# State-space phase: the products of turned rows and input columns shared by GpSimd, ScalarE and VectorE, with TensorE's small jobs in another order

### What is the reference?

```python
x_dbl = u @ x_proj_w.T                       # u: 256 rows x 256 inner channels
dt, Bm, Cm = jnp.split(x_dbl, [DT_RANK, DT_RANK + D_STATE], axis=-1)   # D_STATE = 16
delta = softplus(dt @ dt_proj_w.T + dt_proj_b)
dA  = exp(delta[..., None] * A)
dBu = delta[..., None] * Bm[:, :, None, :] * u[..., None]
h_t = dA_t * h_(t-1) + dBu_t                 # along the 256 rows
y_t = sum_n h_t[n] * C_t[n]
```

### What was edited?

The product for the even state of a pair stays on GpSimd, as one instruction with a broadcast column in place of two with a scalar. The product for the odd state goes to ScalarE (pairs 0, 2, 4, 6) or VectorE (pairs 1, 3, 5, 7), with semaphores of their own. On TensorE, `dbl_out` goes from pair 4 to 3, `pre_out` from 5 to 4, `carry` and `out` to pair 4, `turn_y` behind the first half of the convolution, and `ranks` from the end of a block to pair 0 of the next. `slots` goes from the start of a block to the end of pair 1. On ScalarE, `soft` goes ahead of the decays of pair 7, and `store` later.

```diff
@@ GpSimd: weigh(t, s, p)
-                for n in (2 * p, 2 * p + 1):
-                    for g in range(TB):
-                        ins = nc.gpsimd.tensor_scalar(wb[:, n, g, :], duT[:, g, :], bct[s][:, g, n:n + 1], None, ALU.mult)
+                for n in (2 * p,):
+                    ins = nc.gpsimd.tensor_tensor(wb[:, n, :, :], duT[:], bct[s][:, :, n:n + 1].to_broadcast([P, TB, 256]), ALU.mult)
                 ins.then_inc(S["wb_ready"], 1)
@@ ScalarE
+            def weigh(t, s, p):
+                ac.wait_ge(S["duT_ready"], t + 1)
+                ac.wait_ge(S["bct_ready"], t + 1)
+                wait(ac, S["fed"], CH * (t - 1) + 2 * p + 2)
+                n = 2 * p + 1
+                for g in range(TB):
+                    ins = nc.scalar.activation(wb[:, n, g, :], duT[:, g, :], ACT.Copy, scale=bct[s][:, g, n:n + 1])
+                ins.then_inc(S["wb_act"], 1)
...
                 duT_in(t)
+                weigh(t, s, 0)
...
                     unit(t + 1, 1 - s)
-                if t >= 2:
-                    store(t - 2)
+                weigh(t, s, 2)
                 decays(t, 2)
                 if more:
                     turn_in(t + 1)
                 decays(t, 3)
+                weigh(t, s, 4)
+                if t >= 2:
+                    store(t - 2)
                 if t >= 1:
                     yT_in(t - 1)
                 decays(t, 4)
+                weigh(t, s, 6)
                 decays(t, 5)
...
-                decays(t, 7)
                 if more:
                     soft(t + 1)
+                decays(t, 7)
@@ TensorE: feed(t, s, k)
-                pe.wait_ge(S["wb_ready"], NP * t + k // 2 + 1)
-                c = k % 2
+                c, p = k % 2, k // 2
+                pe.wait_ge(S["wb_ready"], NP * t + p + 1)
+                if p % 2 == 1:
+                    pe.wait_ge(S["wb_vec"], NP // 2 * t + p // 2 + 1)
+                else:
+                    pe.wait_ge(S["wb_act"], NP // 2 * t + p // 2 + 1)
@@ TensorE: small jobs by pair
                         skip(t, s)
+                        if t > 0 and routed(t - 1) is not None:
+                            ranks(routed(t - 1))
                     elif p == 1:
+                        if more:
+                            conv_in(t + 1, 1 - s, 0)
                         if t > 0:
                             turn_y(t - 1, min(t + 1, NB - 1))
-                        if more:
-                            conv_in(t + 1, 1 - s, 0)
                     elif p == 2:
-                        if t > 0:
-                            carry(t - 1, 1 - s)
                         if more:
                             conv_in(t + 1, 1 - s, 1)
                     elif p == 3:
                         if more:
                             res_in(t + 1, 1 - s)
-                        if t > 0:
-                            out(t - 1)
+                            dbl_out(t + 1, 1 - s)
                     elif p == 4:
                         if more:
-                            dbl_out(t + 1, 1 - s)
+                            pre_out(t + 1, 1 - s)
+                        if t > 0:
+                            carry(t - 1, 1 - s)
+                            out(t - 1)
                     elif p == 5:
-                        if more:
-                            pre_out(t + 1, 1 - s)
                         if t >= 2:
                             turn_rows(t - 2)
...
-                        if routed(t) is not None:
-                            ranks(routed(t))
@@ VectorE
+            def weigh(t, s, p):
+                ve.wait_ge(S["duT_ready"], t + 1)
+                ve.wait_ge(S["bct_ready"], t + 1)
+                wait(ve, S["fed"], CH * (t - 1) + 2 * p + 2)
+                n = 2 * p + 1
+                for g in range(TB):
+                    ins = nc.vector.tensor_scalar(wb[:, n, g, :], duT[:, g, :], bct[s][:, g, n:n + 1], None, ALU.mult)
+                ins.then_inc(S["wb_vec"], 1)
...
-                if t > 0 and routed(t - 1) is not None:
-                    slots(routed(t - 1))
+                weigh(t, s, 1)
                 for p in range(NP):
...
                         choose(routed(t))
+                    if p == 1 and t > 0 and routed(t - 1) is not None:
+                        slots(routed(t - 1))
+                    if p in (0, 2, 4):
+                        weigh(t, s, p + 3)
```

More of the change, by code:

```diff
@@ L344, in mamba @@
                  "pool_step", "pre_ready", "mag_ready", "em_ready", "lg_ready", "pos_ready",
-                 "delta_ready", "du_ready", "du_turned", "duT_ready", "wb_ready", "decayed", "fed", "scanned", "c_ready", "prodded",
+                 "delta_ready", "du_ready", "du_turned", "duT_ready", "wb_ready", "wb_act", "wb_vec", "decayed", "fed", "scanned", "c_ready", "prodded",
                  "summed", "gated", "y_turned", "yT_ready",
@@ L577, in steps_out @@
                 wait(ac, S["wb_ready"], NP * (t - 1))
+                wait(ac, S["wb_vec"], NP // 2 * (t - 1))
                 nc.scalar.activation(bct[s][:], bctP, ACT.Copy).then_inc(S["bct_ready"], 1)
@@ L613, in duT_in @@
                 wait(ac, S["wb_ready"], NP * t)
+                wait(ac, S["wb_vec"], NP // 2 * t)
                 nc.scalar.activation(duT[:], duTP, ACT.Copy).then_inc(S["duT_ready"], 1)
```

### What does the profiler show before the change?

How to read it: one execution, slowest core, us unless ns; L and a number is a source line. 1 busy time by engine, 2 the same in 40 slices (tenths; PEclk the granted TensorE clock), 3 DMA queues, 4 the chain that set the end, 5 groups by cost and what they waited for, 6 DMA issues and landing times. The chain is left out here.

```text
span 3070.6 us, 51871 instructions
## 1 busy us (share of the span) xinstructions
PE 2454.7 (80%) x17359; PEld 1894.0 (62%) x17359; DVE 1845.5 (60%) x3849; ACT 1612.6 (53%) x4523; POOL 1371.7 (45%) x1963
## 2 busy tenths in 40 slices
PE   5667676776589599998995499799999759998486
PEld 4567565665579366665663377466666447765385
DVE  4566565655422376775778834477777437766445
ACT  4565555655222277776555333587877336654111
POOL 6888899897645211110223121322221135532754
PEclk8788787887689699999997689799999879999698
DMA  8400000000166200000000400000000000000266
GB/s 347 166 1 1 1 10 6 4 10 3 55 186 193 73 1 2 2 1 7 1 1 8 67 1 1 17 1 1 1 1 1 8 17 1 1 1 16 86 189 201
DMA packets 73992, 130.00 MB, mean 42 GB/s; under 512 B 29113, under 2 KB 47361, under 8 KB 69634
## 3 DMA queue, kind: packets, MB, share of 16 engines
q1 hardware_dynamic: 62210, 103.46, 11.0%
q0 software_dynamic: 9216, 19.02, 1.7%
q10 hardware_dynamic: 2304, 4.20, 0.4%
HBM read 69.23 MB, written 57.41 MB: 41 GB/s over the span
## 5 line engine op out<-in xcount | busy, mean ns | idle before, releaser
L416 POOL TENSOR_SCALAR s_wb<-s_duT,s_bct 128x256 f32<-128x256 f32 x512 | 461.8, 921 | 9.4 <-ACT s_duT L614 8.9
L947 DVE TENSOR_TENSOR_SCAN s_state<-s_decay,s_inP 128x512 f32<-128x512 f32 x256 | 297.5, 1203 | 155.4 <-PE s_inP L689 80.1
L689 PE MATMUL s_inP<-ident,s_wb 128*128 128x128 f32 x1024 | 181.1, 311 | 118.9 <-POOL s_wb L416 90.4
L1860 ACT ACTIVATE s5a_prob<-s5a_scoreP,s5a_nmax 128x256 f32<-128x256 f32 x512 | 235.5, 481 | 23.0 <-DVE s5a_nmax L2040 21.4
L1860 ACT ACTIVATE s2s_prob<-s2s_scoreP,s2s_nmax 128x128 f32<-128x128 f32 (+1 forms) x512 | 208.2, 425 | 42.8 <-DVE s2s_nmax L2038 39.4
L607 ACT ACTIVATE s_decay<-s_delta,s_aneg 128x255 f32<-128x255 f32 x512 | 214.9, 496 | 25.7 <-POOL s_delta L435 25.5
L689 PEld LDWEIGHTS s_inP<-ident,s_wb 128*128 128x128 f32 x1024 | 141.3, 163 | 135.9 <-issue 88.4
L3621 POOL DMA_INDIRECT parts<-m_y,m_to x160 | 153.1, 957 | 133.8 <-DVE m_y L3712 108.8
L2040 DVE TENSOR_REDUCE s5a_nmax<-s5a_scoreP 128x4 f32<-128x1024 f32 x128 | 156.2, 1220 | 68.0 <-PE s5a_scoreP L1961 66.0
L956 DVE TENSOR_TENSOR s_state<-s_state,s_cP 128x512 f32<-128x512 f32 x256 | 163.2, 678 | 54.1 <-PE s_cP L701 53.1
L2038 DVE TENSOR_REDUCE s2s_nmax<-s2s_scoreP 128x2 f32<-128x256 f32 (+1 forms) x256 | 130.1, 549 | 76.6 <-PE s2s_scoreP L1956 74.4
(11 more groups left out here) (645 smaller groups left out, 6286.2 us busy)
## 6 DMA issues: line engine op xcount, KB each, us to landing
sorted<-blank SPq DMA_DIRECT2D x32, 1105.0 KB, 28.3
m_w<-in_m_w SPq DMA_DIRECT2D x40, 512.0 KB, 4.1
m_w<-in_m_w SPq DMA_DIRECT2D x40, 384.0 KB, 3.7
m_xin<-sorted SPq DMA_DIRECT2D x80, 130.0 KB, 2.7
m_back<-parts SPq DMA_DIRECT2D x16, 256.0 KB, 6.6
m_back<-parts ACTq DMA_DIRECT2D x16, 256.0 KB, 7.1
s4w_mats<-s_scratch SPq DMA_DIRECT2D x4, 1024.0 KB, 12.6
parts<-m_y,m_to POOLq DMA_INDIRECT x160, 3.4
```

The source lines that it names most:

```text
L416: ins = nc.gpsimd.tensor_scalar(wb[:, n, g, :], duT[:, g, :], bct[s][:, g, n:n + 1], None, ALU.mult)
L689: ins = nc.tensor.transpose(inP[i % 3][:, a, g * P:(g + 1) * P], wb[:, k // 2 * 2 + a, g, c * P:(c + 1) * P], ident[:])
L947: nc.vector.tensor_tensor_scan(flat(state[i % RING][:, c]), flat(decay[c][:, 2 * p:2 * p + 2, :]), flat(inP[(2 * i + c) % 3][:]), 0.0, ALU ...
L1860: ins = nc.scalar.activation(prob[i][:, h, a:b], scoreP[i][:, h, a:b], ACT.Exp, bias=nmax[:, p % 4, h, r:r + 1], accum_out=den[s][:, r, 2 ...
```

### How long did it take before?

| | |
|---|---|
| time, median of 3 | 3072.2 us (3064.97 to 3076.64) |
| profiled execution's own time, span | 3072.39 us, 3070.6 us |
| granted TensorE clock, mean | 0.883 |
| busy: TensorE matmul, VectorE, ScalarE, GpSimd | 80%, 60%, 53%, 45% |
| GpSimd's products, line 416 | 512 instructions, 461.8 us |
| scans, line 947 | 256 instructions, 297.5 us; idle ahead of them 155.4 us |
| products with C, line 956 | 256 instructions, 163.2 us; idle ahead of them 54.1 us |

### What happened to the run time?

New time over old: 0.9594, so faster.

The changed kernel takes 2951.39 us (median of four runs, 2946.31 to 2955.78) against 3074.42 us for the kernel before on the same chip. The ratio is 0.9594, with a 95% interval of 0.955 to 0.9638: 123 us less, where 112 were forecast. The profiled execution has a span of 2944.6 us, 126.0 less than before. Nearly all of that lies in the touched phase: its last VectorE instruction (`map_own`) starts at 709.2 us, 831.3 before.

A forecast was written before the change was run, and what follows sets the result against it. The prediction held that no engine is full inside a block and that VectorE stands still 12.82 us per seam. 7.4 less 0.4 is 7 us per block, 112 us over 16 blocks, giving 2960 us, range 2900 to 3020.

The forecast's parts named there:

- 112 were forecast: Whole kernel: 7 us less per block, over 16 blocks 112 us.
- From the transposed du to the first scan 2.4 us less: Seam, behind duT: GpSimd's four products, 3.7 us, become one wide product of about 1.27 us, saving 2.4 us.
- The exponential some 5 us earlier: End of a block: earlier inner products and softplus start the next block's exponential some 5 us earlier.
- Of the 12.82 us standstill 5 to 6 remain: Seam: VectorE's 12.82 us standstill shrinks to some 5 to 6: decays of step 0, duT, first product, first feed.
- More comes from the order than from the products: Seam: earlier inner products and softplus should save more than the 2.4 us from quicker products.
- no engine is full inside a block: Loop of 16 blocks, 47.9 us each: no engine was held to be full inside a block.
- The steps lose 0.4 us per block: Eight pair steps of a block: they hardly gain; 0.4 us per block is taken off the 7.4 saved.
- the 2 forecast: Pair steps: VectorE gets about 2 us more work per block, in part inside its 0.83 us waits.
- The wait of 0.83 us in the step it showed: Inner step of 4.45 us: VectorE works 3.6 and waits 0.83 us for TensorE's spread columns.
- The danger named: Pair steps: added products or blocked TensorE lengthen each of 128 by 1 us, giving 3088 us; chance of slower 0.04.
- The seam was priced at 7.4 us less per block: Seam between blocks: 7.4 us saved per block, before 0.4 is taken off.

### Why was the prediction right in its sum, and which of its steps missed?

The main cause of the measured 123 us: the time from the scans of a block's last pair to the first scan of the next block (the seam) was cut, from 239.4 to 132.5 us over 15 seams, and with it VectorE's standstill there, from 183.6 to 61.0 us. Both halves of the change do it. With the new products and the old order of small jobs the kernel took 3013.3 us, 60 us less than before; with the new order and the old products 3049.5 us, 24 us less; with both 2951.4 us, 123 us less, 39 us more than the two alone add up to.

In the quiet seams, where no rows are sent and nothing is routed, the two simply add: the products alone took 2.5 us off, the order alone 4.1, both 6.6. They do not add in two other places. In three seams around the blocks that send rows (8, 9 and 12), the order alone took nothing off (16.3, 14.2 and 16.3 us with it and before), because GpSimd, with 32 one-input products of 0.92 us per block, has no idle time when the early exponential arrives; on top of the new products it took 3.8 to 3.9 us off each of them. And the eight pair steps of a block grew by 22.7 us in all with the order alone, but shrank by 13.7 with the products alone and by 11.4 with both.

- From the transposed du to the first scan 2.4 us less: right, 7.75 to 5.13 us in a block that sends rows, 5.70 to 3.18 in a quiet one. The wide product was priced at 1.27 us from another pass over 128x512; it took 1.04 (median) to 1.06 (mean).
- The exponential some 5 us earlier, a figure that no row gave: the mechanism was right, the size was off. Measured against the scans of the last pair it moved from 0.78 to 4.62 us ahead, 3.8 us.
- Of the 12.82 us standstill 5 to 6 remain: right for blocks that send rows, 5.73 us. In a quiet block it went from 10.78 to 1.82 + 1.17 = 2.99 us.
- More comes from the order than from the products: right in the seams, 46.1 against 36.2 us over 15, and failed in the kernel's time, 24 against 60 us. Taken out of the finished change, the order is worth 62 us and the products 98. The prediction priced the products only on the way from duT to the first scan and held that no engine is full inside a block. But GpSimd was busy 145.4 of 170 us (230 to 400 us) and 152.0 of 170 (400 to 570) in the kernel before, and its queue decides in the blocks that send rows whether an early exponential is of use.
- The steps lose 0.4 us per block: failed in sign. The steps lost 11.4 us over 16 blocks, 0.7 us each, though VectorE's four pairs of added products cost 0.61 us each where nothing held them up, 2.4 us per block for the 2 forecast. (The wait of 0.83 us in the step it showed is not in every step: 54.1 us over 128 steps are 0.42 each.) In the kernel before, the products of pair 1 came 3.7 us after those of pair 0, and TensorE's third feed waited for them with all else queued behind. With quicker products step 0, from the first scans of a block to the second, went from 7.64 to 6.73 us (mean of blocks 1 to 5), 11.7 us over 16 blocks. Step 4 grew by 22.8 us, from 4.01 to 5.42 each in the same five blocks, since the earlier inner products stand ahead of the spread columns on TensorE. The rest of the account is steps 3, 5 and 6, which lost 13.9, 8.4 and 10.9 us, against 4.3 and 6.2 gained in steps 1 and 2. Step 6 goes with the order (3.42 us in a quiet block with the order alone, 4.40 with the products alone); the others are not taken apart.
- Left out of the sum: ranking and slotting at three of the seams. These seams went from 20.0 to 10.6 us; with ranks and slots alone put back they take 16.6.
- The danger named, that the added products and the earlier inner products lengthen the steps by more than the seams give back, did appear in step 4, but small: with the inner products alone put back by a pair the steps are 13.3 us shorter and the seams 34.5 us longer, and the kernel takes 2967.4 us.

That 112 us forecast came so near the 123 measured is in part luck. The seam was priced at 7.4 us less per block; the three seams with ranking gave 9.4 each and the other twelve 6.55, which makes 107 / 15 = 7.1. Fifteen such seams were there and not sixteen, and the steps gave 11 us where a loss of 6 was counted.

Of the 62 us that the order is worth in the finished kernel, the inner products, softplus, and ranks and slots were each put back alone (16, 16 and 13 us by the medians). In the traces the three lengthen the seams by 34.5, 19.4 and 17.9 us, 71.8 together, against 70.7 with the whole old order; so nothing in the seams is left for the moves of `carry`, `out`, `turn_y` and `store`, which were not tried singly. What they do to the steps stays open.

### What carries over to other kernels?

Where a block ends in a chain over several engines, moving the head of the chain forward pays only if every in-order queue on it is free when its input comes; look for idle time ahead of each link in the trace. Where the queues were free here, an earlier head and a shorter tail simply added; where one was full, the earlier head gave nothing until that queue was shortened. So price the two moves together, and for each kind of block by itself. When a producer engine is taken off its limit, look also at the consumer's queue behind it: one late input holds up all that is queued after it, and the profile may put the wait down to another engine. Work moved earlier on an in-order engine is paid where it lands, here 1.4 us in step 4 of each block.

### What did the runs show of the hardware that was not expected?

A one-input product on GpSimd costs more per column than a two-input one: 0.92 us for 256 columns (3.6 ns each), against 1.04 us for 512 columns (2.0 ns) with the factor as a broadcast second input, and 1.27 us with two full inputs. A one-input instruction with two operations over 512 columns took 1.94 us, so the shorter instruction alone is not the reason. The Trainium skill, "GPSIMD Engine Reference", section "Engine selection", says that one-input operations on GpSimd run roughly at line rate and two-input ones at about half of VectorE's speed. The measurement differs for the first and decides: VectorE's one-input product of 256 columns took 0.347 us, GpSimd's 0.92. For two inputs this case is near it: 1.27 us on GpSimd, 0.67 us for VectorE's product with C, both over 512 columns.

VectorE's product is slowed by GpSimd's at the seam: its median is 0.347 us, but where the two start together one took up to 1.235 us. The timeline of a quiet seam of the changed kernel:

```profile
231.67 1.40 DVE L1024 TENSOR_SCALAR s_wb<-s_duT,s_bct 128x256 f32<-128x256 f32 x2 [1.82 <-ACT s_duT L625]
231.72 4.26 POOL L415 TENSOR_TENSOR s_wb<-s_duT,s_bct 128x512 f32<-128x512 f32 x4 [0.63 <-ACT s_duT L625]
```

The pair took 1.40 us there, 0.61 at 355.06, where GpSimd was sending rows; ScalarE made its product beside it in both, so it is not ScalarE's that slows it. The first of the pair took 0.35 us, while GpSimd's product that started 0.05 us behind it took 1.20 us. The second started at 231.94 us, inside that product (231.72 to 232.92), and ended at 233.07, after 1.13 us. The longest GpSimd product was 1.206 us, against 1.065 in the run where VectorE made none. The Trainium skill, "SBUF — State Buffer", section "Who interferes with whom", says that a VectorE `tensor_scalar` can run in a mode that shares a pair of ports with GpSimd, that whichever of the two is issued first holds the pair for its whole instruction, and that the other is blocked until then; this trace agrees in that the second VectorE product ended just behind GpSimd's. At the seam it cost little: the first feed waits for GpSimd's first product, which was 0.16 us longer than its median of 1.042, and the scans kept their 1.20 us.
